# Attention band block: tokens times scores in 32-key, 64-channel tiles, one dense score bank, and a new order of work

### What does this kernel compute?

```python
xn = layernorm(x)                                   # no weights, eps 1e-5
q, k, v = split(xn @ W_qkv + b_qkv)                 # 128 channels each
scores = einsum('bid,bjd->bij', q, k) / sqrt(128 * 32)
scores = scores * band_mask(span=32)                # own key and the 31 before, no softmax
att = layernorm(einsum('bij,bjd->bid', scores, v)) * ln_w + ln_b
w = round_to_int4(kernel)                           # one scale, from max |kernel|
ffn = xn @ w + bias + (xn @ a) @ b
out = x + att + ffn
```

### What does the change do?

The three score banks become one (`sy_ps`, eight tiles of 64 columns), masked in two operations per batch. The token product becomes, per tile, eight matmuls of 32 keys by 64 channels by 64 queries, whose results for each group of 32 keys stand in a bank of their own (`mix_ps`, four banks). Each 32-query span then has two parts: its own and the one from the key group before. ScalarE copies the latter to SBUF (`ahead`), VectorE adds the two into `sxT`. The mixing is done per batch (4 times), not per unit (8 times). The orders of all engines are new: the feed-forward products move behind the last mixing, the first four tiles and the key projection's copy go to VectorE, the mask is built from one diagonal, and the last second norm is taken in two halves.

```diff
-            def mix_tokens(u, bank):
...
-                for k in range(TILES):
...
-                    queries = min(REACH, UTOK - k * C)
-                    last = nc.tensor.matmul(bank[:, k * C:k * C + queries], xt[:, t, :], sm[:, t, 0:queries],
-                                            start=(k == 0), stop=(k == TILES - 1 and not h), skip_group_check=True)
...
+            def mix_tokens(b):
+                for k in range(ROW):
+                    if k % TILES == 0:
+                        pe.wait_ge(sm_ready, 2 * b + 1 + k // TILES)
+                    t = ROW * b + k
                     for a in range(GROUPS):
+                        keys = slice(a * SPAN, (a + 1) * SPAN)
+                        for c in (0, 2 * SPAN):
+                            chans = slice(c, c + 2 * SPAN)
+                            queries = SPAN if k == ROW - 1 and a == GROUPS - 1 else REACH
+                            into = a * 512 + k * REACH
+                            last = nc.tensor.matmul(mix_ps[chans, into:into + queries], xt[keys, t, chans],
+                                                    sm[keys, t, 0:queries], start=True, stop=True,
+                                                    tile_position=(a * SPAN, c))
+                last.then_inc(mix_done, 1)
...
-            def evacuate_sx(u, bank):
-                act.wait_ge(sx_done, u + 1)
-                nc.scalar.activation(sxT[:, u * UTOK:(u + 1) * UTOK], bank[:, :], ACT.Copy).then_inc(sxT_ready, 1)
+            def evacuate_ahead(u):
+                b, h = divmod(u, 2)
+                act.wait_ge(mix_done, b + 1)
+                parts = mix_ps[:, :].rearrange("p (n k r) -> p k n r", n=GROUPS, r=REACH)
+                first = h * TILES * GROUPS + 1
+                nc.scalar.activation(ahead[:, b, first:first + TILES * GROUPS, :].rearrange("p (k n) q -> p k n q", n=GROUPS),
+                                     parts[:, h * TILES:(h + 1) * TILES, :, SPAN:REACH],
+                                     ACT.Copy).then_inc(ahead_ready, 1)
...
+            def mask_scores(b, n):
...
+                dve.wait_ge(s_done, b + 1)
+                cols = sy_ps[:, n * TILES * REACH:(n + 1) * TILES * REACH]
+                nc.vector.tensor_tensor(sm[:, (2 * b + n) * TILES:(2 * b + n + 1) * TILES, :],
+                                        cols.rearrange("p (k r) -> p k r", r=REACH),
+                                        mask[:, :].unsqueeze(1).to_broadcast([C, TILES, REACH]),
                                         ALU.mult).then_inc(sm_ready, 1)
+            def add_spans(u):
+                b, h = divmod(u, 2)
+                dve.wait_ge(ahead_ready, 2 * b + 2)
+                own = mix_ps[:, :].rearrange("p (n k r) -> p k n r", n=GROUPS, r=REACH)
+                whole = sxT[:, u * UTOK:(u + 1) * UTOK].rearrange("p (k n q) -> p k n q", n=GROUPS, q=SPAN)
+                first = h * TILES * GROUPS
+                nc.vector.tensor_tensor(whole[:, :, :, :], own[:, h * TILES:(h + 1) * TILES, :, 0:SPAN],
+                                        ahead[:, b, first:first + TILES * GROUPS, :].rearrange(
+                                            "p (k n) q -> p k n q", n=GROUPS), ALU.add).then_inc(sxT_ready, 1)
...
# TensorE's order in the last third
             transpose_unit(7)
+            pe.wait_ge(att_ready, 4)
             attention_out(3, o_ps[1])
-            ffn(1)
             project_z(7)
+            pe.wait_ge(att_ready, 6)
             attention_out(4, o_ps[0])
-            mix_tokens(5, sx_ps)
+            pe.wait_ge(sm_ready, 6)
             scores(3)
+            pe.wait_ge(sxT_ready, 6)
+            mix_tokens(3)
+            pe.wait_ge(att_ready, 8)
             attention_out(5, o_ps[1])
-            mix_tokens(6, sx_ps)
-            ffn(2)
+            pe.wait_ge(sm_ready, 8)
+            pe.wait_ge(wf_ready, 1)
+            ffn(0, sy_ps)
+            pe.wait_ge(att_ready, 10)
             attention_out(6, o_ps[0])
-            mix_tokens(7, tz_ps)
-            ffn(3)
+            pe.wait_ge(zT_ready, 9)
+            ffn(1, tz_ps)
+            pe.wait_ge(res_ready, 1)
+            ffn(2, sy_ps)
+            pe.wait_ge(att_ready, 12)
             attention_out(7, o_ps[1], 0, 1)
...
```

More of the change, by code:

```diff
@@ L110, in band_block_kernel, with mix_bank @@
         tz_ps = pb("tz_ps")
-        s_ps = [pb(f"s_ps{n}") for n in range(3)]
-        sx_ps = pb("sx_ps")
+        sy_ps = pb("sy_ps")
+        mix_ps = ctx.enter_context(nc.psum_tensor("mix_ps", [C, GROUPS * 512], F32))
         o_ps = [pb(f"o_ps{n}") for n in range(2)]
-        y_ps = pb("y_ps")
+        def mix_bank(n):
+            return mix_ps[:, n * 512:(n + 1) * 512]
         x_first_in = [sem(f"x_first_in{n}") for n in range(2)]
@@ L240, in _ @@
                                     base=0, pattern=[[-1, C]], channel_multiplier=1).then_inc(ident_set, 1)
+            pool.wait_ge(pool_chain, 2)
+            nc.gpsimd.affine_select(out=diagonal[:, :], in_=diagonal[:, :], compare_op=ALU.is_ge, fill=0.0,
+                                    base=0, pattern=[[1, C + SPAN]], channel_multiplier=-1).then_inc(pool_chain, 1)
+            nc.gpsimd.memset(centre[:, :], -1.0 / C).then_inc(pool_chain, 1)
+            pool.wait_ge(pool_chain, 3)
+            nc.gpsimd.affine_select(out=diagonal[:, :], in_=diagonal[:, :], compare_op=ALU.is_ge, fill=0.0,
+                                    base=SPAN - 1, pattern=[[-1, C + SPAN]],
+                                    channel_multiplier=1).then_inc(diagonal_set, 1)
+            pool.wait_ge(pool_chain, 4)
             nc.gpsimd.affine_select(out=centre[:, :], in_=centre[:, :], compare_op=ALU.not_equal,
@@ L245, in _ @@
             nc.gpsimd.memset(eps_col[:, :], EPS)
[L246 to L261, removed]
+            nc.gpsimd.memset(inv_rows[:, :], 1.0 / C).then_inc(constants_set, 1)
             def inverse_deviation(g):
@@ L292, in second_norm, with last_second_norm @@
                                         ALU.pow).then_inc(rstd2_ready, 1)
[L294 to L298, removed]
+            def last_second_norm(n):
+                first = (UNITS - 1) * TILES + n * HALF
+                own = slice(first, first + HALF)
+                pool.wait_ge(last_vareps2_ready, n + 1)
+                nc.gpsimd.tensor_tensor(rstd2[:, own], vareps2[:, own], minus_half[:, 0:HALF],
+                                        ALU.pow).then_inc(last_rstd2_ready, 1)
             def add_x(u, n=0, count=2):
@@ L328, in _ @@
             normalise(18)
-            normalise(17)
+            normalise(16)
+            normalise(20)
+            normalise(23)
             second_norm(0)
-            normalise(21)
-            normalise(23)
             inverse_deviation(7)
             first_shift(7)
+            second_norm(1)
             add_x(0)
-            second_norm(1)
+            normalise(28)
+            normalise(31)
             second_norm(2)
@@ L439, in _ @@
             evacuate_v()
-            first_xT(1, sx_ps)
             normalise(5)
             first_z(0, tz_ps)
-            first_z(1, sx_ps)
+            first_xT(1, mix_bank(1))
             evacuate_xT(1)
+            first_z(1, mix_bank(1))
             evacuate_z(1)
+            normalise(11)
+            normalise(9)
             evacuate_xT(2)
+            normalise(15)
+            evacuate_ahead(0)
+            evacuate_ahead(1)
+            evacuate_z(2)
+            evacuate_wv()
             evacuate_a()
[L448 to L451, removed]
             evacuate_xT(3)
-            evacuate_sx(1, sx_ps)
-            normalise(19)
+            normalise(17)
+            normalise(22)
             evacuate_z(3)
@@ L493, in link, with evacuate_k @@
                 ins.then_inc(dve_chain, 1)
+            def evacuate_k():
+                dve.wait_ge(qkvT_done, 1)
+                dve.wait_ge(bias_ready, 1)
+                nc.vector.tensor_scalar(qkvT[:, C:2 * C], o_ps[1][:, 0:C], float(C), bias_col[:, 1:2], ALU.mult,
+                                        ALU.add).then_inc(kT_ready, 1)
             def moments(t):
@@ L527, in normalise @@
             def normalise(t):
[L528 to L534, removed]
-                    dve.wait_ge(mask_set, 1)
[L536 to L540, removed]
-                                        ALU.mult).then_inc(sm_ready, 1)
+                if group_of(t) < OWN_SHIFT:
+                    dve.wait_ge(negated_ready, NEGATED.index(t) + 1)
+                    nc.vector.tensor_scalar(xt[:, t:t + 1, :], x_sb[:, t:t + 1, :], rstd[:, t:t + 1],
+                                            negated[:, t:t + 1], ALU.mult, ALU.subtract).then_inc(xt_dve, 1)
+                else:
+                    wait_shift(dve, t)
+                    nc.vector.tensor_scalar(xt[:, t:t + 1, :], x_sb[:, t:t + 1, :], rstd[:, t:t + 1],
+                                            shift[:, t:t + 1], ALU.mult, ALU.add).then_inc(xt_dve, 1)
@@ new lines, in mask_scores @@
```

(125 more changed lines are left out.)

327 lines of the change are left out of this document (134 added, 193 removed).

### What does the profiler show before the change?

How to read it: one execution, slowest core, us unless ns; L and a number is a source line. 1 busy time by engine, 2 the same in 40 slices (tenths; PEclk the granted TensorE clock), 3 DMA queues, 4 the chain that set the end, 5 groups by cost and what they waited for, 6 DMA issues and landing times.

```text
span 54.3 us, 1545 instructions
## 1 busy us (share of the span) xinstructions
PE 48.8 (90%) x544; PEld 41.9 (77%) x544; DVE 40.5 (74%) x170; ACT 30.0 (55%) x111; POOL 37.9 (70%) x66
## 2 busy tenths in 40 slices
PE   2999999999999999999999999999999999998000
PEld 2899795859759678589689869969999999997000
DVE  2769996969999996993998499056588754889800
ACT  0381977344694599469989336857619093600000
POOL 4857598386899884978972967162893979799500
PEclk9999999999999999999999999999999999999995
DMA  0499948940000000000000000606000051238593
GB/s 0 141 289 286 263 110 246 326 140 6 12 0 0 0 0 0 0 12 6 6 0 0 0 12 0 185 8 192 2 12 0 0 160 33 78 115 235 151 281 105
DMA packets 9249, 4.63 MB, mean 85 GB/s; under 512 B 517, under 2 KB 9242, under 8 KB 9242
## 3 DMA queue, kind: packets, MB, share of 16 engines
q1 hardware_dynamic: 8676, 4.21, 26.8%
q10 hardware_dynamic: 566, 0.33, 2.0%
HBM read 2.44 MB, written 2.10 MB: 84 GB/s over the span
## 4 chain that ended last, share of the span: by engine, by line
PE 79%; POOL 6%; DVE 4%; ACT 2%; POOLq 1%; issue 1%; DVEq 0%
PE sx_ps L808 14%; PE tz_ps L749 13%; PE o_ps L822 12%; PE tz_ps L734 7%; PE y_ps L834 7%; PE s_ps L757 6%; POOL att L305 4%; PE o_ps L723 3%; PE tz_ps L723 3%; ACT xtT L413 2%; DVE res_out L563 2%; PE tz_ps L808 2%; POOL rstd L297 2%; PE o_ps L840 2%; DVE att L547 2%; POOLq L44 1%
## 5 line engine op out<-in xcount | busy, mean ns | idle before, releaser
L305 POOL TENSOR_TENSOR att<-att,x_sb 128x512 f32<-128x512 f32 (+1 forms) x9 | 10.3, 1154 | 2.1 <-DVE att L547 2.1
L267 POOL TENSOR_TENSOR rstd<-vareps,minus_half 128x2 f32<-128x2 f32 (+2 forms) x8 | 8.1, 1014 | 3.4 <-DVE vareps L514 3.3
L427 ACT ACTIVATE sq_junk<-o_ps 128x128 f32<-128x128 f32 x30 | 7.9, 280 | 4.1 <-PE o_ps L822 4.1
L808 PEld LDWEIGHTS sx_ps<-sm,xt 128*128 128x128 f32 x56 | 8.2, 190 | 2.1 <-issue 1.8
L547 DVE SCALAR_TENSOR_TENSOR att<-o_ps,rstd,lnw_b 128x128 f32<-128x128 f32 x30 | 8.5, 344 | 1.4 <-POOL rstd L291 1.3
L539 DVE TENSOR_TENSOR sm<-s_ps,mask 128x480 f32<-128x480 f32 (+3 forms) x13 | 6.9, 560 | 2.6 <-PE s_ps L757 2.6
L822 PEld LDWEIGHTS o_ps<-wv_sb,sxT 128*128 128x128 f32 x60 | 7.4, 191 | 1.7 <-ACT sxT L421 0.6
L808 PE MATMUL sx_ps<-sm,xt 128*128 128x160 f32 (+1 forms) x56 | 8.6, 295 | 0.0
L822 PE MATMUL o_ps<-wv_sb,sxT 128*128 128x128 f32 x60 | 8.2, 278 | 0.0
L501 DVE BATCH_NORM_STATS2 stats<-x_sb 128x6 f32<-128x128 f32 x32 | 7.8, 283 | 0.5 <-DMA x_sb<-in_L_attn_x_dram 0.4
L749 PE MATMUL tz_ps<-xtT,g_sb 128*128 128x512 f32 x14 | 7.7, 629 | 0.2
(11 more groups left out here) (115 smaller groups left out, 80.4 us busy)
## 6 DMA issues: line engine op xcount, KB each, us to landing
x_sb<-in_L_attn_x_dram SPq DMA_DIRECT2D x7, 256.0 KB, 4.3
out_dram<-res_out SPq DMA_DIRECT2D x7, 256.0 KB, 2.3
x_sb<-in_L_attn_x_dram SPq DMA_DIRECT2D x2, 128.0 KB, 2.4
wqkv_sb<-in_L_attn_W_qkv_dram ACTq DMA_DIRECT2D x1, 128.0 KB, 2.6
out_dram<-res_out SPq DMA_DIRECT2D x1, 128.0 KB, 2.4
out_dram<-res_out ACTq DMA_DIRECT2D x1, 128.0 KB, 2.3
wqkv_sb<-in_L_attn_W_qkv_dram ACTq DMA_DIRECT2D x1, 64.0 KB, 3.3
wf_raw<-in_L_ffn_kernel_dram SPq DMA_DIRECT2D x1, 64.0 KB, 3.8
```

Of the source, the lines that this page charges most:

```text
L267: nc.gpsimd.tensor_tensor(rstd[:, own], vareps[:, own], minus_half[:, 0:end - first], ALU.pow).then_inc(rstd_ready, 1)
L305: nc.gpsimd.tensor_tensor(att[:, own, :], att[:, own, :], x_sb[:, own, :], ALU.add).then_inc(resid_ready, 1)
L427: last = nc.scalar.activation(sq_junk[:, t % (2 * TILES), :], bank[:, k * C:(k + 1) * C], ACT.Square, scale=float(C) ** -0.5, accum_out=ss ...
L808: last = nc.tensor.matmul(bank[:, k * C:k * C + queries], xt[:, t, :], sm[:, t, 0:queries], start=(k == 0), stop=(k == TILES - 1 and not h ...
```

### How long did it take before?

| what | value |
|---|---|
| time, median of 3 (range) | 56.73 us (56.17 to 57.0) |
| the profiled execution's own time | 56.13 us |
| its span in the trace | 54.3 us |
| TensorE busy (matmuls / weight loads) | 48.8 us (90%) / 41.9 us (77%) |
| VectorE busy | 40.5 us (74%) |
| ScalarE busy | 30.0 us (55%) |
| GpSimd busy | 37.9 us (70%) |
| granted TensorE clock, mean | 0.988 |

### Faster or slower?

Run time went up by 5.0%.

The changed kernel takes 60.31 us (median of 4, 59.05 to 61.21) beside 56.52 us before: ratio 1.050, 95% interval 1.032 to 1.067, slower. The ratios here leave disturbed executions out, the medians do not, and where a profiled execution of an experiment was disturbed, the span given for it is that of its shortest execution. The profiled executions are 59.66 and 56.13 us, their spans 57.8 and 54.3 us, so the trace shows the 3.5 us.

A forecast was written before the change was run, and what follows sets the result against it. The prediction took TensorE to bound the kernel where the change acts. About 3.5 us less TensorE work, with 2 us taken back for the longer way and later quantisation, was netted at about 1.2 us less: 55.5 us, range 53.0 to 58.0.

The forecast's parts named there:

- TensorE bounds the kernel around the change: From about 10 us to 45.5 us the chain of waits was said to run through TensorE almost without a break.
- The size of the saving: Token mixing on TensorE: 1.2 to 1.4 us per batch in place of 2.2, about 3.5 us less work.
- 36 records of the old mixing: Token mixing on TensorE: the new one was said to issue 128 records in place of 36.
- What is given back: 2 us taken back from TensorE's saving for the longer way to attention output and later quantisation on VectorE.
- VectorE's additions: Eight new span additions on VectorE, each like the 512-wide sum at 0.69 us, 5.5 us in all.
- the longer way from scores to attention output: Two masks, two copies and two additions, nearly 4 us per batch, with little for TensorE to fill it.
- quantisation that comes later: Quantisation coming later on VectorE, priced within the 2 us taken back.
- what the masks give back: VectorE gets back about 4 us from masking 512 columns a batch instead of 1280.
- The way in which I said it could go wrong: Mixing keeps the scores' pace, VectorE's queue stalls TensorE: about 58.2 us; slower by over 2% had chance 0.25.
- the scores' pace per record: Mixing records on TensorE as slow as the scores' 64 in 1.02 us: 2.0 us a batch, almost nothing won.
- the int4 weights: VectorE's fuller queue delays masks and the int4 weights, so that TensorE stalls; part of the 58.2 us case.

### Why was the prediction wrong?

I forecast 55.5 us, about 1.2 us less, within 53.0 to 58.0. The time is 60.31 us beside 56.52.

**The main cause.** TensorE had no time to spare: in the kernel before it was idle for 0.30 us of the 49.06 us between its first and last matmul; in the changed kernel it is idle for 4.06 of 52.68 us. The new mixing saves about 2 us of matmul time, other records get slower by about as much, and the 3.8 us of new gaps remain. TensorE's last matmul ends 3.6 us later, and the span grows by 3.5 us.

**TensorE bounds the kernel around the change.** Right for the kernel before, where 79% of the chain of waits runs through it. In the changed kernel it is 51%: the gaps break the chain, and from 42.6 us on it runs mostly through ScalarE, GpSimd and VectorE.

**The size of the saving.** The estimate was 1.2 to 1.4 us per batch in place of 2.2, about 3.5 us in all. An undisturbed mixing takes 1.50 us, so 2.8 us; with its interruptions and restarts the four take 6.8 us on the chain (11.8% of 57.8 us) in place of 8.9, and 2.1 us are left. This term was too high by a factor of 1.3 to 1.7; with the 2 us that the forecast took back, it comes out between 0.1 and 0.8 us faster, so it does not turn the sign by itself. (The prediction's 36 records of the old mixing per batch are 18 in the trace; the sum does not use them.)

**What is given back: the step that failed.** The prediction took back 2 us for VectorE's additions, for the longer way from scores to attention output, and for quantisation that comes later. It named the longer way rightly and gave it too small a price, and it had no term at all for instructions that come late and for work that slows down behind tiles. In place of 2 us stand 3.8 us of new idle time on TensorE and about 2 us of slower records, of which the start below is not shown to belong to the change. By kind:
- Waits for other engines, 2.3 us in the trace. Mixing by whole batches means that a batch's scores, two masks, its mixing, two copies and the additions follow each other, and TensorE has too little other work: 0.64 us for the mask of the last batch, 0.47 us for a copy of zT behind the mixing's copies. Such waits run side by side. With the zT product moved into the mixing, the first two gaps were gone and a wait of 1.17 us for the additions stood there; with the additions left out too, a wait of 0.66 us for a small copy; the scores of the next batch began at 22.6 and 22.3 us, beside 22.4 without these edits.
- Stretches on no engine, 1.6 us: 0.82 and 0.34 us inside mixings, 0.42 us in the small products of the feed-forward weight. The prediction had nothing of the kind. They are instructions that arrive late: they stand behind TensorE's 449th, 961st and 1217th instruction, 512 and 256 apart, and wherever such a stretch of 0.3 us or more appears in the variants it stands behind one of these instructions, also where the order of work was changed and another product stands there. Each ends 1.2 to 1.5 us after the transfer of a 16 KB instruction packet ended. With half the mixing matmuls (tiles of 128 channels) all three vanished. Length alone does not make them: the kernel before with its mixing cut into eight, 992 matmul records, had none. In the changed kernel a batch's 128 mixing records and as many weight loads are used up in 1.5 us.
- Change of form. The four transposes behind a mixing took 0.59 us in place of 0.45, and in the kernel before with its mixing cut into strips of 32 channels the same products behind tiles took 0.15 to 0.2 us longer; without any gap on TensorE that kernel was 5.3% slower than with its mixing uncut. The Trainium skill, page "TensorEngine Tiling (Array Packing)", section Tiling Modes, says that a change of the tiling mode drains the engine; the trace agrees, with these 0.15 to 0.2 us.
- The start, at most 0.8 us: in the trace of the changed kernel TensorE's records became fast at about 11 us, in that of the kernel before at about 9. The slow records cost 1.4 us there, but with a fast start TensorE waits 0.9 us for a normalised tile in place of 0.2. Variants of the changed kernel with and without a matmul put into the idle 0.37 us ahead of it had the fast pace from 8 us on. So it varies between executions and is not shown to come from the change; what sets it stayed open.

**VectorE's additions.** Their own size was right, 5.2 us for 5.5, and so was what the masks give back, 3.9 us for 4. As a cause they are minor: with the additions left out the span is 1.1 us under that of a run with the same start, the median is 58.17 us, and the kernel is still 4.1% slower than before.

**The way in which I said it could go wrong.** It was half right: TensorE does stall, but the mixing did not keep the scores' pace per record (11.7 ns beside 16), and the int4 weights were not late: VectorE had them at 26.6 us, and TensorE came for them at 28.6 us.

Not settled: how the 3.5 us divide between waits and late instructions, since what was freed from one was taken by the other, and no run brought the time of the kernel before back. Even with the additions and the late instructions both out the kernel stayed 3.9% slower; that run used the tiles of 128 channels, whose 2.0 us per batch save little of the 2.2, and TensorE was still idle for 2.1 us. Nor is the slow start separated from the rest.

### What carries over to other kernels?

Where an engine without gaps sets the end, price a change by the gaps that it brings to that engine, not by the matmul time that it saves: here 2.1 to 2.8 us saved stood against 3.8 us of new idle time and about 2 us of slower records. Ask of every stage that becomes coarser (here per batch, not per unit) which ready work fills the time until its result is back, and expect several waits of the same length side by side, so that closing one shows the next. Small tiles had three prices here besides the time of their columns: 0.15 to 0.2 us behind each change of form, more instructions in a short time, and partial results that other engines must add.

The Trainium skill, page "TensorEngine Tiling (Array Packing)", section Performance Considerations, warns that tiling speeds up TensorE but not the evacuation of PSUM. The trace agrees: a batch is mixed in 1.50 us, and its two copies and two additions take 1.09 and 1.29 us behind that.

### What did the runs show of the hardware that I had not expected?

- Two tiles of 32 keys by 64 channels cost less than one of 32 by 128: 128 records in 1.50 us (11.7 ns each, 23.4 a pair) beside 64 records in 1.99 to 2.05 us (31 to 32 ns).
- TensorE can stand still for 0.3 to 1.0 us in the middle of a row of ready matmuls, on no engine, in every run behind the same instructions by count (the 449th, 961st, 1217th), until 1.2 to 1.5 us after a packet of instructions was transferred. The Trainium skill, page "Runtime: NRT & Kernel Launch", section Instruction fetch mechanics, says that instructions come in 16 KiB blocks and that the cost of a block is mostly hidden. The trace shows packets of that size (7, 0.11 MB); here the cost was not hidden three times, for 1.6 us in all.
- The granted clock reads 1.00, the 2.4 GHz level, from the first matmul on, and yet records of 128 columns follow each other at 0.21 us in the first 9 to 11 us and at 0.11 us later. The trace holds no record of the granted clock before 11.36 us in the changed kernel and 8.65 us in the kernel before, just where the pace changes; the 1.00 ahead of that is not a measurement. In the run with tiles of 128 channels alone the clock was recorded as 0.50, the 1.2 GHz level, from 9.62 to 13.03 us, behind idle stretches of 0.4 and 0.9 us, and the same four transposes took 414 ns a record there, beside 427 ns in the changed kernel's start and 279 ns in a run where the clock had risen. So the slow start has the pace of the 1.2 GHz level. Up to 11.36 us TensorE of the changed kernel had idled 0.37 and 0.19 us; with the matmul put back the clock's first record stands at 7.2 us, behind matmuls without a gap since 1.05 us.
